# A graph layer and a mixture of experts on one core: prologue reordered, one-hots moved to GpSimd, norms, sums and ranks placed anew

## The chip, the cores and the metric

One core of a Trainium2 chip runs the whole program in one launch. The metric is the device time of one execution in microseconds (us).

## The reference

There are 1250 nodes with 512 features and 41250 edges (sorted by target, each with a weight). The first layer is a graph convolution on the normalised nodes, the second a mixture of 8 experts of which each node uses 2; both add to their input.

```python
x = x + gnn(layernorm(x), ...)
x = x + moe(layernorm(x), ...)
# gnn
msg = (inputs @ W_gcn)[src] * edge_attr[:, None]
h = segment_sum(msg, dst) + b_gcn
return h @ W_fc.T + b_fc
# moe
probs = softmax(xf @ Wr); w, idx = top_k(probs, 2)
h = gelu(xf @ w1); out += g[:, None] * (h @ w2)      # for each expert, with its gates
```

## The kernel before, in words

The program is written engine by engine: each engine has its own list of instructions, in the order of the code, and waits on counting semaphores. SyncE (SP) and ScalarE (ACT) issue plain transfers, GpSimd (POOL) the indirect ones and those that add.

**Prologue.** The nodes lie in 10 tiles of 128, loaded in three parts (tiles 0 to 2, 3 to 5, 6 to 9). TensorE turns each tile (`turn_x`, L1259) and multiplies it by the centred weights (`product_x`, L1269); ScalarE copies the turned tile and the product (L606, L600). The weights are centred by VectorE (L799) with column sums that TensorE makes (L1277). VectorE makes rows of edge data from source, target and weight (L788 to L814), and waits first for all 12 transfers of them (L786). TensorE turns these rows in `turn_edges` (L1244), after node tile 5; ScalarE copies them (`copy_columns`, L621 and L623). VectorE also makes mean and variance of the three parts of the nodes (`stats_x`, L755) and the reciprocal of the deviation (`scale_x`), ScalarE the square root (`prologue_std`). ScalarE scales all ten products by it (L642), after the last part.

**Edge stage.** 324 tiles of 128 edges. A *batch* is 14 tiles: VectorE makes their one-hots (`one_hots`: `one_src` L852, and `key_w` L859; every third batch the factors too, L836 to L841), into a ring of 3, so batch b waits until TensorE has used batch b - 3. There are 24 batches, b = 0 to 23. A *unit* is 7 tiles, half a batch: TensorE multiplies (L1336) into one of three banks, and ScalarE copies the result (`copy_adjacency`, L650); 47 units, v = 0 to 46. A *group* is 3 units: `aggregate` (L1363) needs ScalarE's copies of all three, and is placed after the first unit of the next group. Its result is copied by ScalarE (L656) and put in its window of nodes by `combine` (L1380), with a one-hot of the targets, `one_dst`, that VectorE makes (`target`, L960). There are 16 groups. After 4, 7, 10, 13, 15 and 16 groups VectorE adds the sum (`add_sum`, L929). From complete nodes TensorE makes expert scores (`logits`, L1401) and the second projection (`project`, L1389).

Placed between the batches and units by tables of numbers: `FC_AFTER` (after which unit a node tile is projected), `STATS_AFTER` and `SCALE_AFTER` (in which batch VectorE makes its statistics and its scale), `SUM_AFTER`, `LG_AFTER`. ScalarE's square root `node_std` (L660) and normalisation `node_norm` (L664) stand 2 and 3 units after the projection. The expert weights come in 16 pieces of 512 KB (L453) through 2 buffers: ScalarE makes the high half (`split_high`, L596), VectorE the low half (`split_low`, L919), and piece n is loaded when the low half of piece n - 2 is done.

**Routing, round one.** For the first 6 node tiles VectorE ranks the scores (`choose`, L973 on, in batch 21), TensorE counts positions (`positions`, L1412, after unit 44), VectorE makes slot numbers (`numbers` L1006 on, `slots` L1040 on) and operands for the list (`operands`, L1061 on), TensorE the list of nodes (`list_nodes`, L1426), VectorE its integers (`nodes`, L1088), and which expert each slot tile has (`experts_of`, L1095: all slot tiles in one partition).

**Slot tiles.** Normalised rows are stored to memory (L459), GpSimd gathers 128 of them for a slot tile (L515, when the first 6 tiles of rows are stored and the list is there), and TensorE turns them (L1463) and does up (L1481) and down (L1504); 24 slot tiles. Round two of the routing (the other 4 node tiles) runs beside the first of them. Last, GpSimd fetches each node's two results and VectorE adds them.

Of the kernel before, what the change touches and what calls it, by code (L numbers as in the profile page):

```python
# [60 lines left out]
FC_AFTER = [16, 19, 25, 28, 33, 35, 42, 45]  # L61
LOGITS_AFTER = [3 * e + 4 for e in SUM_ENDS[:4]]
# [29 lines left out]
SUM_AFTER = [copied_after(3 * e + 1) for e in SUM_ENDS[:4]]  # L92
LG_AFTER = [copied_after(v) for v in LOGITS_AFTER[:3]]
TARGET_AFTER = [copied_after(max(3 * g - 2, 0)) for g in range(ALL_GROUPS - 1)]
assert max(SUM_AFTER + LG_AFTER + TARGET_AFTER) < BATCHES
# [76 lines left out]
def gnn_moe_kernel(nc, x, src, dst, ew, w_gcn, b_gcn, w_fc, b_fc, w_r, w1, w2, const, out):  # L172
    ctx = ExitStack()
    with ctx:
# [86 lines left out]
        assert LISTED * (CHUNK_ROWS + 1) * EXPERTS <= 2 * square  # L261
        ended = edge_flat[0:1, 0:LISTED * (CHUNK_ROWS + 1) * EXPERTS].rearrange("p (m k) -> p m k", m=LISTED)
        expert_f = sb("expert_f", [1, SLOT_TILES])
        expert_k = sb("expert_k", [1, SLOT_TILES], I32)
        expert_i = sb("expert_i", [1, SLOT_TILES], I32)
# [54 lines left out]
        LOGIT_OF = [bank[5]] * 4 + [bank[7]] * 2  # L320
# [4 lines left out]
        s_const, s_edges, s_w = sem("const_in"), sem("edges_in"), sem("w_in")  # L325
# [104 lines left out]
        EDGE_DMAS = 3 * (CHUNKS + 1)  # L430
# [3 lines left out]
        def _(sp):  # L434
            sp.wait_ge(s_pad, 1)
            for a, t in ((src, src_i), (dst, dst_i), (ew, w_row)):
                for c in range(CHUNKS):
                    n = CT if c < CHUNKS - 1 else LAST_FULL
                    sp.dma_start(t[0:n, c, :], edge_view(a, c * CT, n)).then_inc(s_edges, 16)  # L439
                sp.dma_start(t[LAST_FULL:LAST_FULL + 1, CHUNKS - 1, 0:REST],  # L440
                             a[FULL_TILES * P:EDGES].rearrange("(t e) -> t e", t=1)).then_inc(s_edges, 16)
# [53 lines left out]
        def _(pool):  # L495
# [9 lines left out]
            for t in range(TILES):  # L505
# [3 lines left out]
                               accum_op=ALU.add).then_inc(s_xb, 16)  # L509

# [70 lines left out]
        def _(act):  # L581
# [44 lines left out]

            for t in range(TILES):
# [9 lines left out]
            prologue_std(1)  # L637
            prologue_std(2)
            act.wait_ge(s_xg, TILES)
            act.wait_ge(s_rstd, len(X_PARTS))  # L640
            for t in range(TILES):
# [29 lines left out]
            for v in range(UNITS):  # L671
# [887 lines left out]
```

## Time and profile before

| | us |
|---|---|
| median of 3 runs | 275.64 |
| lowest, highest | 274.71, 278.34 |
| the profiled execution | 277.79 |
| its span (first to last instruction) | 276.0 |
| mean granted TensorE clock in it, share of full speed | 0.868 |

All times of rows are from the start of the span of that one execution. A row of the timeline that merges several instructions gives the start of the first and the time to the end of the last; in brackets stands how long the engine sat idle before it, and what released it.

### The profile page before, as it was taken

The numbers are of one execution on the slowest core, as the hardware profiler recorded it, in microseconds if no ns is written. First come the engines' busy times: TensorE is split into PE (matmuls) and PEld (weight loads), VectorE is DVE, ScalarE is ACT, GpSimd is POOL, SyncE is SP. The second block draws the span as 40 slices with busy tenths as digits, with TensorE's granted clock in tenths as the row PEclk, the third lists the DMA queues.
The fourth block names the chain that finished last, engine by engine and source line by source line (L and its number), as shares of the span: only waits on it lengthen the run. The fifth ranks groups of instructions, "written<-read, shape, count | busy, mean of one in ns | idle before, by whom it ended". The sixth has DMA issues, their size and how long they took to land.

```text
span 276.0 us, 5243 instructions
## 1 busy us (share of the span) xinstructions
PE 213.7 (77%) x1831; PEld 176.4 (64%) x1831; DVE 179.4 (65%) x405; ACT 116.3 (42%) x242; POOL 53.9 (20%) x63
## 2 busy tenths in 40 slices
PE   0569843999994989769959786799899999999300
PEld 0469742999993978768958544477476777776100
DVE  1192796559899689958994777996235457337314
ACT  3214817326544345334632214454448455554200
POOL 3004034000000000000000042114122573373160
PEclk9968985679998699959997955799999999999955
DMA  6973368404242222312440125334354588786774
GB/s 198 320 206 54 63 106 134 106 7 150 76 143 88 78 77 78 105 49 71 150 162 2 38 64 173 108 115 143 102 180 150 166 273 279 240 268 213 246 223 138
DMA packets 22502, 38.23 MB, mean 139 GB/s; under 512 B 3280, under 2 KB 9366, under 8 KB 22474
## 3 DMA queue, kind: packets, MB, share of 16 engines
q1 hardware_dynamic: 15370, 21.61, 23.1%
q0 software_dynamic: 4960, 14.04, 20.4%
q10 hardware_dynamic: 2144, 2.20, 2.7%
q8 instruction: 18, 0.29, 0.5%
q14 instruction: 10, 0.08, 0.1%
HBM read 26.37 MB, written 11.47 MB: 137 GB/s over the span
## 4 chain that ended last, share of the span: by engine, by line
PE 47%; DVE 30%; ACT 7%; issue 6%; DMA 5%; SPq 2%; POOL 1%; DVEq 0%; ACTq 0%; POOLq 0%
PE bank L1481 10%; PE bank L1363 10%; PE bank L1504 9%; DVE key_w L859 5%; DVE one_src L852 5%; PE bank L1336 4%; DVE stats L755 3%; PE bank L1463 3%; DVE w_h L919 3%; PE bank L1269 3%; DMA edge_in<-in_edge_weight 2%; PE bank L1389 2%; PE bank L1491 2%; DVE xs L936 2%; SPq L439 1%
## 5 line engine op out<-in xcount | busy, mean ns | idle before, releaser
L515 POOL DMA_INDIRECT xt_in<-x_rows,node_i x24 | 23.4, 973 | 163.4 <-DVE node_i L1088 122.2
L1363 PE MATMUL bank<-xg,adj 128*126 128x128 f32 (+1 forms) x320 | 46.9, 311 | 9.4 <-ACT adj L650 9.2
L1363 PEld LDWEIGHTS bank<-xg,adj 128*126 128x126 f32 (+1 forms) x320 | 43.7, 218 | 10.8 <-ACT adj L650 10.6
L1336 PEld LDWEIGHTS bank<-key_w,one_src 128*128 128x128 f16 x648 | 39.8, 116 | 14.2 <-issue 5.5
L1336 PE MATMUL bank<-key_w,one_src 128*128 128x60 f16 x648 | 42.4, 236 | 8.1 <-ACT adj L650 4.7
L1481 PE MATMUL bank<-w_h,xT_h 128*128 x288 | 37.8, 284 | 0.8 <-issue 0.5
L1504 PE MATMUL bank<-w_h,adj 128*128 x144 | 35.4, 382 | 1.5 <-DVE adj L1178 1.3
L1481 PEld LDWEIGHTS bank<-w_h,xT_h 128*128 128x128 f16 x288 | 28.7, 101 | 6.1 <-issue 1.9
L852 DVE TENSOR_TENSOR one_src<-iota_b,edge_b 128x1792 f16<-128x1792 f16 (+1 forms) x24 | 25.3, 1053 | 11.2 <-PE bank L1336 11.1
L650 ACT ACTIVATE adj<-bank 128x420 f32<-128x420 f32 (+1 forms) x47 | 23.9, 519 | 18.5 <-PE bank L1336 18.4
L1178 DVE TENSOR_TENSOR adj<-bank,adj 128x256 f16<-128x256 f32 x24 | 10.2, 424 | 30.3 <-ACT adj L709 30.2
L859 DVE TENSOR_TENSOR key_w<-one_hi,dl_w 128x1680 f16<-128x1680 f16 (+1 forms) x24 | 23.9, 997 | 0.3
L716 ACT ACTIVATE stage<-bank 128x512 f32<-128x512 f32 x24 | 14.3, 597 | 21.8 <-PE bank L1504 21.8
L1504 PEld LDWEIGHTS bank<-w_h,adj 128*128 128x128 f16 x144 | 14.2, 99 | 14.4 <-issue 3.0
L1171 DVE TENSOR_TENSOR xT_h<-bank,xT_h 128x512 f16<-128x512 f32 x24 | 16.5, 689 | 5.8 <-ACT xT_h L696 4.9
L919 DVE SCALAR_TENSOR_TENSOR w_h<-stage,w_h 128x1024 f16<-128x1024 f32 x16 | 19.4, 1210 | 0.3 <-ACT w_h L596 0.3
L656 ACT ACTIVATE part_h<-bank 126x128 f32<-126x128 f32 (+1 forms) x16 | 4.4, 277 | 31.6 <-PE bank L1363 31.6
L1269 PE MATMUL bank<-wgr,xT 128*128 128x136 f32 x80 | 13.4, 319 | 5.4 <-DVE wgr L799 3.6
L1463 PE MATMUL bank<-cst,xt_in 128*128 128x128 f32 x96 | 15.4, 286 | 2.8 <-DVE xT_h L1171 2.5
L596 ACT ACTIVATE w_h<-stage 128x1024 f16<-128x1024 f32 x16 | 16.7, 1046 | 0.4 <-DMA stage<-in_L_ffn_W 0.4
L1389 PE MATMUL bank<-wfcT,hT 128*128 128x512 f32 x20 | 13.9, 784 | 3.0 <-DVE hT L929 3.0
L1269 PEld LDWEIGHTS bank<-wgr,xT 128*128 128x128 f32 x80 | 12.1, 225 | 6.1 <-issue 3.8
(180 smaller groups left out, 280.7 us busy)
## 6 DMA issues: line engine op xcount, KB each, us to landing
stage<-in_L_ffn_W SPq DMA_DIRECT2D x16, 512.0 KB, 3.8
y_slots<-stage SPq DMA_DIRECT2D x24, 256.0 KB, 3.1
xs<-in_L_gnn_b_fc POOLq DMA_DIRECT2D x10, 256.0 KB, 5.8
x_rows<-xn SPq DMA_DIRECT2D x10, 256.0 KB, 4.5
out<-xn SPq DMA_DIRECT2D x9, 256.0 KB
xs<-in_x ACTq DMA_DIRECT2D x2, 768.0 KB, 8.0
xs<-in_x SPq DMA_DIRECT2D x1, 768.0 KB
xt_in<-x_rows,node_i POOLq DMA_INDIRECT x24, 3.9
```

The source lines that it names most:

```text
L515: pool.indirect_dma_start(out=xt_in[:, m % SB, :], out_offset=None, in_=x_rows[0:last_row, :], in_offset=bass.IndirectOffsetOnAxis(ap=node ...
L650: act.activation(o, ADJ[v % len(ADJ)][:, 0:n * KEYS].rearrange("p (t b s) -> p t b s", t=n, s=SPAN), ACT.Copy, scale=1.0 / W_SCALE).then_i ...
L852: dve.tensor_tensor(one_src[:, r, 0:n, :, :], labels(P, n), edges(B_LO, q0, n, P), ALU.is_equal)
L859: dve.tensor_tensor(key_w[:, r, 0:n, :, :, :, :].rearrange("p q h s k u -> p q h (s k) u"), one_hi[:, f:f + n, :, :].rearrange("p q h (o u ...
L919: dve.scalar_tensor_tensor(out=dest[:, 1, :], in0=stage[:, n % 2, :], scalar=WS, in1=dest[:, 0, :], op0=ALU.mult, op1=ALU.subtract).then_i ...
L1269: ins = pe.matmul(bank[2 + t % 2][:, 0:WIDE], xT[:, t % 2, k, :], wgr[:, k, :], start=(k == 0), stop=(k == KD - 1))
L1336: ins = pe.matmul(o, one_src[:, r, q, :, u], key_w[:, r, q, :, :, k, u].rearrange("p h s -> p (h s)"), start=(k == 0), stop=(k == 1))
L1363: ins = pe.matmul(AGG[0:m, 0:HID], adj[:, g % 2, b, 0:m], xg[:, b, 0:HID], start=(b == 0), stop=(b == TILES - 1))
L1389: pe.matmul(FC_OF[t % 2][:, :], hT[:, SLACK + t * P:SLACK + (t + 1) * P], wfcT[:, :], start=True, stop=True).then_inc(s_fc, 1)
L1463: ins = pe.transpose(XT[:, k * P:(k + 1) * P], xt_in[:, m % SB, k * P:(k + 1) * P], ident)
L1481: ins = pe.matmul(HPRE[:, 0:FFN], xT_h[:, m % SB, x_h, k, :], w, start=(i == 0), stop=(i == len(terms) - 1))
L1504: ins = pe.matmul(Y[:, :], hid_h[:, m % SB, h_h, k, :], w, start=(i == 0), stop=(i == len(terms) - 1))
```

## The change

Thirteen edits, all of place, order or engine; the arithmetic is the same.

- The edge data come in 3 transfers for each of source, target and weight (4 before), with a semaphore for each of the three, and VectorE waits for each only where it first uses it.
- VectorE: `stats_x(0)` ahead of the edge rows, the centred weights right after the source's bits, `stats_x(1)` ahead of the turned edge rows, `stats_x(2)` between batches 0 and 1, each `scale_x` earlier.
- ScalarE: `prologue_std` of the first two parts early, `copy_columns` one tile earlier, and the scaling of the products in three parts.
- TensorE: `turn_edges` after tile 4.
- `one_dst` is made by GpSimd, behind its ten transfers that add the bias to the nodes.
- Sums and scores one batch earlier, one group of scores fewer; projections 1 to 3 units later (statistics and scales follow); `node_std` in unit 2b + 1 of the batch b that made the statistics, `node_norm` in unit 2b + 1 of the batch that made the scale.
- `choose` for round one in batch 19, `positions` after unit 40, `numbers` and `slots` in batch 21, `operands` in batch 22, `list_nodes` after unit 46; the instructions behind the last batch in another order.
- `experts_of` holds one slot tile per partition, and TensorE reads an expert from that partition.

```diff
-FC_AFTER = [16, 19, 25, 28, 33, 35, 42, 45]
-LOGITS_AFTER = [3 * e + 4 for e in SUM_ENDS[:4]]
+FC_AFTER = [18, 20, 28, 30, 36, 38, 44, 46]
+LOGITS_AFTER = [3 * e + 5 for e in SUM_ENDS[:3]]
...
-SUM_AFTER = [copied_after(3 * e + 1) for e in SUM_ENDS[:4]]
-LG_AFTER = [copied_after(v) for v in LOGITS_AFTER[:3]]
+SUM_AFTER = [copied_after(3 * e + 1) - 1 for e in SUM_ENDS[:4]]
+LG_AFTER = [copied_after(v) - 1 for v in LOGITS_AFTER]
...
+            pool.wait_ge(s_dval, 1)
+            for g in range(ALL_GROUPS):
+                if g >= 2:
+                    pool.wait_ge(s_comb, g - 1)
+                pool.tensor_scalar(one_dst[:, g % 2, :], iota, dval[:, g:g + 1], None, ALU.is_equal).then_inc(s_odst, 1)
...
                 if t:
                     copy_xg(t - 1)
-                if t == 6:
+                if t == 1:
+                    prologue_std(0)
+                if t == 5:
                     for c in range(CHUNKS):
                         copy_columns(c)
-                if t == 8:
-                    prologue_std(0)
+                if t == 6:
+                    scale_xg(0)
+                if t == 7:
+                    prologue_std(1)
+                if t == 9:
+                    scale_xg(1)
...
-                    if v == FC_AFTER[t] + 2:
+                    if v == 2 * STATS_AFTER[t] + 1:
                         node_std(t)
-                    if v == FC_AFTER[t] + 3:
+                    if v == min(2 * SCALE_AFTER[t] + 1, UNITS - 1):
                         node_norm(t)
...
+            stats_x(0)
-            dve.wait_ge(s_edges, 16 * EDGE_DMAS)
+            dve.wait_ge(s_edges[0], 16 * EDGE_DMAS)
...
-                if c < 2:
-                    stats_x(c + 1)
-                scale_x(c)
+                if c == 0:
+                    scale_x(1)
+                    stats_x(2)
+                if c == 1:
+                    scale_x(2)
...
-                step(dve.tensor_tensor(ended[:, 0:e1 - e0, 0:n],
...
+                step(dve.tensor_scalar(ended[:, 0:n], ends[0:SLOT_TILES, 0:n // EXPERTS, :].rearrange("p c e -> p (c e)"),
+                                       tile, None, ALU.is_lt))
...
-                for g in range(ALL_GROUPS - 1):
-                    if b == TARGET_AFTER[g]:
-                        target(g)
...
-                if b == 21:
+                if b == LG_AFTER[2]:
                     choose(0, EARLY_NODES)
-                if b == BATCHES - 1:
-                    node_logits(3)
-                    node_stats(6)
+                if b == BATCHES - 3:
                     numbers(0)
-                    node_scale(6)
                     slots(0)
-                    target(ALL_GROUPS - 1)
+                if b == BATCHES - 2:
                     operands(0)
...
-                if t == X_PARTS[1][1] - 1:
+                if t == 4:
                     turn_edges()
...
-                if v == 44:
+                if v == 40:
                     positions(0)
+                if v == UNITS - 1:
+                    list_nodes(0)
```

VectorE's list at the start of the edge rows (`w_h` is scratch space there, `wgr` the centred weights, `rows` the edge rows). Before:

```order
L788 TENSOR_SCALAR w_h<-edge_in 126x384
L789 TENSOR_SCALAR w_h<-edge_in 126x384
L790 TENSOR_TENSOR rows<-edge_in 126x384
L792 TENSOR_TENSOR w_h<-edge_in,cst 126x384
L794 TENSOR_TENSOR start_rel<-edge_in,cst 126x3
L795 CAST rows<-w_h 126x384
L796 CAST rows<-w_h 126x384
L797 TENSOR_SCALAR w_h<-rows 126x384
L799 SCALAR_TENSOR_TENSOR wgr<-bank,wgr 128x544
```

The same place in the change:

```order
L775 BN_STATS stats<-xs 128x6 x3
L778 BN_AGGR mv<-stats 128x2 x3
L809 TENSOR_SCALAR w_h<-edge_in 126x384
L810 TENSOR_SCALAR w_h<-edge_in 126x384
L812 SCALAR_TENSOR_TENSOR wgr<-bank,wgr 128x544
L815 CAST rows<-w_h 126x384
L816 CAST rows<-w_h 126x384
L818 TENSOR_TENSOR rows<-edge_in 126x384
```

The centred weights moved from ninth to third of the edge instructions, and the first part's statistics went ahead of all of them.

ScalarE's list at its first two second-round norms (`adj` is a unit's copy, `part_h` a group's, `std` and `xn` the root and the normalisation of a node tile, `w_h` the high half of a piece of weights). Before, from unit 18's root on:

```order
L660 ACTIVATE std<-mv,cst 128x1
L650 ACTIVATE adj<-bank 128x7x10x6
L664 ACTIVATE xn<-xs,nmr,rstd 128x512
L596 ACTIVATE w_h<-stage 128x1024
L650 ACTIVATE adj<-bank 128x7x10x6 x2
L656 ACTIVATE part_h<-bank 126x128
L660 ACTIVATE std<-mv,cst 128x1
```

In the change, from unit 25's root on:

```order
L680 ACTIVATE std<-mv,cst 128x1
L670 ACTIVATE adj<-bank 128x7x10x6 x2
L676 ACTIVATE part_h<-bank 126x128
L684 ACTIVATE xn<-xs,nmr,rstd 128x512
L680 ACTIVATE std<-mv,cst 128x1
L606 ACTIVATE w_h<-stage 128x1024
L670 ACTIVATE adj<-bank 128x7x10x6 x2
L684 ACTIVATE xn<-xs,nmr,rstd 128x512
```

The root moved from unit 18 to unit 25 and the normalisation from unit 19 to unit 27; a piece of weights now stands between the copies of units 27 and 28.

VectorE's list late in the edge stage, from batch 21 on in the change (`n_i` is the first instruction of `numbers`). Before, it stands behind the last batch (the two one-hots of 256 and 240 columns):

```order
L852 TENSOR_TENSOR one_src<-iota_b,edge_b 128x256
L859 TENSOR_TENSOR key_w<-one_hi,dl_w 128x240
L929 TENSOR_TENSOR hT<-bank,hT 128x290
L960 TENSOR_SCALAR one_dst<-cst,dval 128x128
L953 TENSOR_TENSOR lg<-bank,xg 128x16
L936 TENSOR_TENSOR xs<-bank,xs 128x512
L755 BN_STATS stats<-xs 128x6
L758 BN_AGGR mv<-stats 128x2
L1006 TENSOR_SCALAR n_i<-bank 128x8
```

In the change:

```order
L876 TENSOR_TENSOR one_src<-iota_b,edge_b 128x1792
L883 TENSOR_TENSOR key_w<-one_hi,dl_w 128x1680
L962 TENSOR_TENSOR xs<-bank,xs 128x512
L775 BN_STATS stats<-xs 128x6
L778 BN_AGGR mv<-stats 128x2
L945 SCALAR_TENSOR_TENSOR w_h<-stage,w_h 128x1024
L1027 TENSOR_SCALAR n_i<-bank 128x8
```

The slot numbers moved ahead of the last two batches, and `one_dst` is gone from this list.

## Rows read from the trace of the kernel before

**Rows 1.** The page's first part: busy time of each engine.
```profile
PE 213.7 (77%) x1831; PEld 176.4 (64%) x1831; DVE 179.4 (65%) x405; ACT 116.3 (42%) x242; POOL 53.9 (20%) x63
```
**Rows 2.** A stretch: length, busy of PE, PEld, DVE, ACT, POOL, granted clock, DMA, GB/s.
```profile
16.00:22.00 6.00, 5.73 (x26) 5.76 (x27) 5.79 (x14) 1.18 (x4) 0.00 (x0) 0.50 0.46 151
```
**Rows 3.** Timeline of VectorE in the prologue: start, us, engine, line, instruction.
```profile
12.80 0.36 DVE L788 TENSOR_SCALAR w_h<-edge_in 126x384 int32<-126x384 int32 x1 [7.13 <-DMA edge_in<-in_edge_weight]
...
15.40 0.72 DVE L799 SCALAR_TENSOR_TENSOR wgr<-bank,wgr 128x544 f32<-128x544 f32 x1
...
19.76 0.55 DVE L814 TENSOR_REDUCE bad<-edge_in 126x1 f32<-126x384 f32 x1
...
30.01 1.09 DVE L852 TENSOR_TENSOR one_src<-iota_b,edge_b 128x1792 f16<-128x1792 f16 x1
```
**Rows 4.** Timeline of TensorE from the prologue to the first slot tile.
```profile
16.27 2.15 PE L1269 MATMUL bank<-wgr,xT 128*128 128x136 f32 x8 [3.63 <-DVE wgr L799]
...
25.68 1.46 PE L1244 MATMUL bank<-cst,rows 126*128 126x126 f32 x12
...
47.64 4.60 PE L1363 MATMUL bank<-xg,adj 128*126 128x128 f32 x20
...
68.75 2.46 PE L1363 MATMUL bank<-xg,adj 128*126 128x128 f32 x20
...
73.72 2.46 PE L1363 MATMUL bank<-xg,adj 128*126 128x128 f32 x20
...
79.99 2.46 PE L1363 MATMUL bank<-xg,adj 128*126 128x128 f32 x20
...
89.69 4.53 PE L1363 MATMUL bank<-xg,adj 128*126 128x128 f32 x20 [3.73 <-ACT adj L650]
...
119.39 4.63 PE L1363 MATMUL bank<-xg,adj 128*126 128x128 f32 x20 [3.70 <-ACT adj L650]
...
165.69 1.06 PE L1463 MATMUL bank<-cst,xt_in 128*128 128x128 f32 x4
...
170.49 2.44 PE L1481 MATMUL bank<-w_h,xT_h 128*128 x12
```
**Rows 5.** Timeline of ScalarE: the first normalisation, the last piece of weights.
```profile
87.47 0.81 ACT L664 ACTIVATE xn<-xs,nmr,rstd 128x512 f32<-128x512 f32 x1 [2.80 <-DVE nmr L765]
...
137.65 1.06 ACT L596 ACTIVATE w_h<-stage 128x1024 f16<-128x1024 f32 x1 [0.36 <-DMA stage<-in_L_ffn_W]
```
**Rows 6.** Timeline of VectorE in the edge stage: a batch, the ranking, the slot numbers.
```profile
103.34 0.68 DVE L936 TENSOR_TENSOR xs<-bank,xs 128x512 f32<-128x512 f32 x1
...
104.89 1.19 DVE L919 SCALAR_TENSOR_TENSOR w_h<-stage,w_h 128x1024 f16<-128x1024 f32 x1
106.00 1.08 DVE L852 TENSOR_TENSOR one_src<-iota_b,edge_b 128x1792 f16<-128x1792 f16 x1
...
107.94 1.03 DVE L859 TENSOR_TENSOR key_w<-one_hi,dl_w 128x1680 f16<-128x1680 f16 x1
...
136.80 0.55 DVE L973 TENSOR_TENSOR edge_in<-lg 128x384 f32<-128x384 f32 x1
...
140.41 1.09 DVE L852 TENSOR_TENSOR one_src<-iota_b,edge_b 128x1792 f16<-128x1792 f16 x1
...
150.67 0.13 DVE L1006 TENSOR_SCALAR n_i<-bank 128x8 int32<-128x8 f32 x1
...
154.59 0.16 DVE L764 RECIPROCAL rstd<-std 128x1 f32<-128x1 f32 x1 [1.51 <-ACT std L660]
...
157.25 0.29 DVE L960 TENSOR_SCALAR one_dst<-cst,dval 128x128 f32<-128x128 f32 x1
```
**Rows 7.** Transfers by line, the last number us to landing, from the page's sixth part.
```profile
stage<-in_L_ffn_W SPq DMA_DIRECT2D x16, 512.0 KB, 3.8
...
x_rows<-xn SPq DMA_DIRECT2D x10, 256.0 KB, 4.5
```
**Rows 8.** Timeline of GpSimd, the longest instruction that is no transfer.
```profile
1.87 1.23 POOL L503 MEMSET hT<- 128x1350 f32 x1
```

More of the change, by code:

```diff
@@ L91 @@
 SETUP_AFTER = copied_after(UNITS_IN + 1)
-SUM_AFTER = [copied_after(3 * e + 1) for e in SUM_ENDS[:4]]
-LG_AFTER = [copied_after(v) for v in LOGITS_AFTER[:3]]
-TARGET_AFTER = [copied_after(max(3 * g - 2, 0)) for g in range(ALL_GROUPS - 1)]
-assert max(SUM_AFTER + LG_AFTER + TARGET_AFTER) < BATCHES
+SUM_AFTER = [copied_after(3 * e + 1) - 1 for e in SUM_ENDS[:4]]
+LG_AFTER = [copied_after(v) - 1 for v in LOGITS_AFTER]
+assert max(SUM_AFTER + LG_AFTER) < BATCHES
 assert all(LG_AFTER[i] >= SUM_AFTER[i] for i in range(3))
@@ L435, in _ @@
             sp.wait_ge(s_pad, 1)
[L436 to L439, printed above, removed]
+            for i, (a, t) in enumerate(((src, src_i), (dst, dst_i), (ew, w_row))):
+                sp.dma_start(t[:, 0:CHUNKS - 1, :],
+                             a[0:(CHUNKS - 1) * CT * P].rearrange("(c t e) -> t c e", c=CHUNKS - 1, e=P))\
+                    .then_inc(s_edges[i], 16)
+                sp.dma_start(t[0:LAST_FULL, CHUNKS - 1, :], edge_view(a, (CHUNKS - 1) * CT, LAST_FULL))\
+                    .then_inc(s_edges[i], 16)
                 sp.dma_start(t[LAST_FULL:LAST_FULL + 1, CHUNKS - 1, 0:REST],
-                             a[FULL_TILES * P:EDGES].rearrange("(t e) -> t e", t=1)).then_inc(s_edges, 16)
+                             a[FULL_TILES * P:EDGES].rearrange("(t e) -> t e", t=1)).then_inc(s_edges[i], 16)
             sp.wait_ge(s_pad, 2)
@@ L625, in copy_columns, with scale_xg @@
                                scale=W_SCALE).then_inc(s_ecol, 1)
+            def scale_xg(i):
+                act.wait_ge(s_rstd, i + 1)
+                if i == 0:
+                    act.wait_ge(s_xg, 3)
+                for t in range(*X_PARTS[i]):
+                    act.wait_ge(s_xg, t + 1)
+                    act.activation(xg[:, t, 0:HID], xg[:, t, 0:HID], ACT.Copy, scale=rstd[:, t:t + 1]).then_inc(s_xgs, 1)
             for t in range(TILES):
@@ L630, in _ @@
                     copy_xg(t - 1)
[L631 removed]
+                if t == 1:
+                    prologue_std(0)
+                if t == 5:
                     for c in range(CHUNKS):
                         copy_columns(c)
[L634 to L635 removed]
+                if t == 6:
[4 more added lines that the diff above has]
+                    scale_xg(1)
             copy_xg(TILES - 1)
[L637 removed]
             prologue_std(2)
[L639 to L642 removed]
+            scale_xg(2)
             def copy_adjacency(v):
@@ L804, in _ @@
             step(dve.tensor_tensor(ok_win[:, :, :], clip[:, :, :], rel[:, :, :], ALU.is_equal))
+            scale_x(0)
+            dve.wait_ge(s_edges[2], 16 * EDGE_DMAS)
             dve.tensor_scalar(clip[:, :, :], w_row[:, :, :], -W_MAX, W_MAX, ALU.max, ALU.min)
```

88 lines of the change are left out of this document (42 added, 46 removed).

## Prediction

> **What bounds the kernel now.** The page's first part comes first [rows 1]: TensorE is busy 77% of the span and VectorE 65%, so no engine is full, and what the end waits for are the hand-overs between them. Next I cut the span by TensorE's granted clock [rows 2]: from 16 to 22 us it is 0.50, the lower of its two levels (1.2 GHz of 2.4), while TensorE is nearly always busy, and this follows a pause. The timelines of VectorE and TensorE then show which pauses there are. VectorE sits idle 7.13 us until the last edge transfer lands at 12.80, and centres the weights only at 15.40 [rows 3]; for these TensorE waits 3.63 us [rows 4]. Later TensorE stops twice for 3.7 us ahead of an aggregation, at 89.69 and 119.39, both times for ScalarE's copies, and each time the aggregation takes 4.5 to 4.6 us instead of the 2.46 of an undisturbed one [rows 4]: a pause is paid for twice. ScalarE is not slow there, it waits too: its first normalisation sat 2.80 us for VectorE's scale [rows 5], and the copies stand behind it. From 170.49 on TensorE runs slot tiles in an unchanged order, so the change is worth what it moves that first up-projection.
>
> The markers below are the starts of aggregation 0 (47.64), 6 (89.69) and 10 (119.39) and of the first up-projection (170.49) [rows 4].
>
> **Stage 1, to aggregation 0: 10.9 us less.** The statistics of the first nodes, about 2.2 us, go into VectorE's idle time before 12.80 and cost nothing. TensorE was free for the centred weights at 16.27 - 3.63 = 12.64; now the centring waits only for TensorE's column sums, which were done then, so it runs at about 12.3 to 13.0 and the product starts at 13.1. That takes 3.1 us off a pause of 3.63, and the half clock behind it should not come: eight matmuls in 1.1 us and not 2.15. TensorE then reaches `turn_edges` at 19.3 (one node tile earlier as well). VectorE's rows were done at 20.3, 7.5 us after 12.80; without the source's bits (0.6), which now precede the centring, and with a reciprocal (0.15), they follow the centring's start by 7.1: 19.4. So `turn_edges` starts at 19.5 and not 25.68, and the first one-hots, 4.33 later as before, at 23.9 and not 30.01. From there to aggregation 0 it was 17.6 us. Now one of the two statistics between the batches is gone (it lies in VectorE's wait for the turned rows), and six of ten scalings are done earlier. One new wait comes: `scale_x(1)` waits about 1.0 for ScalarE, which has copies and three scalings ahead of that root. Batch 0 (2.5), the wait, four tiles' statistics (2.8) and batch 1 with its first and last small instructions (3.7) make 10.0, four scalings 1.2, and three copies with a unit 1.6: 12.8. Aggregation 0 starts at 36.7. The three saved transfers, 1.3 us of SyncE, I put at nothing, since VectorE no longer waits for the last one; bounds 0 and -1.3.
>
> **Stage 2, to aggregation 6: 8.4 us less.** Undisturbed, a group takes 73.72 - 68.75 = 4.97 us, and one with a score and a projection 79.99 - 73.72 = 6.27 [rows 4]. Six groups with two projections, one score and the set-up of the second layer (1.3) are 33.7 us; before it was 42.05. The difference is work at the lower clock (aggregation 0 alone: 4.60 where 2.46 is undisturbed), the pauses around it and the last pause of 3.73, whose cause, ScalarE behind the norm, is moved away: by its own order VectorE has the scale long before ScalarE asks for it in unit 27. Eight or nine batches of 2 to 4 us, by the parts in [rows 6], are some 27 us of VectorE, so TensorE sets the pace. Aggregation 6 starts at 70.4.
>
> **Stage 3, to aggregation 10: 0.4 us less.** TensorE's work is 4 x 4.97 + 2.3 = 22.2 us (29.7 before). But a new ring of waits stands here. VectorE's scale in batch 13 needs ScalarE's root, now behind the copy of unit 25, so VectorE stops some 3.5 us at about 76. After it come a statistics (1.55), batch 14's one-hots (1.95), a scale (0.26) and the low half of a piece of weights (1.1) [rows 6]: 5 us later, and only then piece 10 is loaded. A piece takes 3.8 us to land [rows 7], and ScalarE needs it in unit 27, ahead of the copies of units 28 and 29. Before, the last such wait was 0.36 us [rows 5]. From unit 25 that makes 13 us to these copies, against 9.5 us of TensorE's work: TensorE stops 3.5, then runs one aggregation at the lower clock (2.2), and loses about 1.4 in small waits. 29.3 in all; aggregation 10 starts at 99.7.
>
> **Stage 4, to the first up-projection: 2.5 us more.** VectorE sets the pace. ScalarE, held by piece 13, gives the root of node tile 2 at 107.3. Then on VectorE: scale and statistics 1.9; batch 19 with factors, 2.9, scores, scale and low half 1.6, and the ranking 140.41 - 136.80 = 3.6 [rows 6]; batch 20 with low half 3.1; batch 21 with statistics and low half 4.6; 0.7 of waiting for the positions, which stand behind aggregation 12 (late, and at the lower clock, for piece 14); numbers and slots 157.25 - 150.67 - 1.51 - 0.27 = 4.8 [rows 6]; batch 22's one-hots 2.5: 132.9. Then unit 44, a projection at the lower clock and unit 45, 3.5; aggregation 14 and its copy 2.6; on ScalarE a root, two normalisations and a copy 2.3: 141. The sixth tile of rows is stored, 4.5 [rows 7], and gathered, 4.7, so the first slot tile is turned at 150 (165.69 before, when the list of nodes came last), and up starts at 153.3, 17.2 us earlier. Positions, ranks and list of round two keep their distance to it.
>
> **GpSimd's one-hots.** VectorE is rid of 16 x 0.2, which the list above already leaves out. GpSimd has no such instruction in the trace: its clearing of 128x1350 took 1.23 us [rows 8] and VectorE's own one-hot 0.29 [rows 6], so one costs 0.3 to 1.2; I take 0.35, the row nearest in size. It lies beside other work, since a group is 5 us. What it may cost is VectorE's time. Nothing in the trace shows both engines computing at once, so the bounds are 0 and, for the nine groups in which VectorE sets the pace, 9 x 0.35 = 3.2: I take 1.6. By the Trainium skill (SBUF — State Buffer, Who interferes with whom) a VectorE instruction with two SBUF inputs and a GpSimd instruction that reads SBUF exclude each other for the whole instruction, whichever starts first; no row here shows it. By that the upper end holds, and it is a rival below.
>
> **Small edits at nothing.** `experts_of(1)` loses 1.3 us on VectorE, beside slot tiles in which TensorE sets the pace (0 to -1.3). TensorE reads an expert with as many instructions as before.
>
> **The sum.** -10.9 - 8.4 - 0.4 + 2.5 + 1.6 = -15.6. The profiled execution took 277.79 (span 276.0 and 1.8 around it): 262.2. It stands 2.15 above the median of the runs, 275.64; with that off, 260.0.
>
> **Rivals.**
> - *The weights don't hold ScalarE.* If VectorE is a batch further ahead than I count, the pieces land in time, as before. Then stage 3 is 22 to 24 us, of which VectorE's list in stage 4 takes nothing back: 6 us more gain, 254. For it: the 0.36 of before. Against it: the new wait of VectorE comes just ahead.
> - *GpSimd and VectorE exclude each other.* VectorE's one-hots leave it hardly a gap, and each GpSimd instruction holds it for its own length and once more for what it then waits: 16 x 0.5 = 8 us instead of 1.6, 266.
> - *A slow GpSimd one-hot.* As long as the clearing, 1.23 us, and all of it lost to VectorE in all 16 groups, it would be 20 us: 278, no gain. From 1.43 us each on (22.8 us) the kernel is over 2% slower, 281 and more. For it: no row bounds it better. Against it: 128 columns, not 1350.
> - *The prologue's lead gets lost* because TensorE falls to the lower clock between batches 0 and 2, as it did: 3 us more, 263.
>
> **How the numbers follow.** The forecast and the lost lead together 0.53, with a range of their own of 256 to 265; weights that don't hold 0.20; the exclusion 0.19; a slow one-hot 0.08, of which 0.05 ends within 2% (270.1 to 281.2, about what a measurement of this kernel tells from no change) and 0.03 above. So faster 0.92, same 0.05, slower 0.03. The range goes from 253, which takes in the first rival, to 268, which takes in the second.
>
> **What would show it.** Right: the product at 13, `turn_edges` near 19.5, aggregation 0 near 37, aggregation 6 near 70 with no pause ahead of it; VectorE idle for `std` in batch 13; ScalarE idle for a piece of weights in units 27 and 34, and TensorE for ScalarE's copies after it; the first turn of a slot tile 5 us after the store of the sixth tile of rows. Wrong: aggregation 0 after 42, which would break stage 1; no wait of ScalarE for weights (the first rival); VectorE's one-hots longer than 1.1 us (the second); `one_dst` over 1 us, or `combine` waiting for GpSimd.

## The result, and the profile after

| | before | changed |
|---|---|---|
| median (lowest to highest), us | 276.99 (274.71 to 280.39) | 267.34 (266.58 to 268.77) |
| ratio, 95% interval | | 0.968 (0.959 to 0.978) |
| the profiled execution, its span, us | 277.79, 276.0 | 268.77, 266.5 |
| mean granted clock of TensorE | 0.868 | 0.892 |

Faster, by 9.65 us between the medians; the forecast was 15.6 less, 260.0. (Medians here and below are over all runs, while a ratio leaves disturbed, slower runs out, so the two can differ by about 1 per cent; of `prologue_alone` only 264.03 and 267.46 were undisturbed, against 274.62 to 277.87 of the kernel before beside it.) The changed kernel was not timed beside the experiments, so against it differences under about 1% are read from the markers of the traces.

The page's first part of the changed kernel, as [rows 1]:

```profile
PE 210.7 (79%) x1831; PEld 174.8 (66%) x1831; DVE 174.6 (66%) x388; ACT 116.2 (44%) x242; POOL 73.5 (28%) x79
```

Busy shares tell nothing of the gain; the markers do. VectorE in the prologue, as [rows 3]:

```profile
9.57 0.33 DVE L809 TENSOR_SCALAR w_h<-edge_in 126x384 int32<-126x384 int32 x1
...
12.77 0.72 DVE L812 SCALAR_TENSOR_TENSOR wgr<-bank,wgr 128x544 f32<-128x544 f32 x1 [2.60 <-PE bank L1290]
...
19.39 0.55 DVE L838 TENSOR_REDUCE bad<-edge_in 126x1 f32<-126x384 f32 x1
...
24.39 1.09 DVE L876 TENSOR_TENSOR one_src<-iota_b,edge_b 128x1792 f16<-128x1792 f16 x1
```

The first edge row starts at 9.57 (12.80 before), the centring at 12.77 (15.40), the last edge row at 19.39 (19.76), the first one-hots at 24.39 (30.01). TensorE, as [rows 4]:

```profile
13.64 1.51 PE L1282 MATMUL bank<-wgr,xT 128*128 128x136 f32 x8
...
20.02 1.50 PE L1257 MATMUL bank<-cst,rows 126*128 126x126 f32 x12
...
33.97 0.95 PE L1349 MATMUL bank<-key_w,one_src 128*128 128x60 f16 x14 [1.69 <-DVE edge_w L892]
...
36.44 4.60 PE L1376 MATMUL bank<-xg,adj 128*126 128x128 f32 x20
...
46.13 3.59 PE L1376 MATMUL bank<-xg,adj 128*126 128x128 f32 x20
...
74.47 2.43 PE L1376 MATMUL bank<-xg,adj 128*126 128x128 f32 x20
...
95.90 4.28 PE L1376 MATMUL bank<-xg,adj 128*126 128x128 f32 x20 [2.65 <-ACT adj L670]
...
103.54 2.46 PE L1376 MATMUL bank<-xg,adj 128*126 128x128 f32 x20
...
126.28 4.45 PE L1376 MATMUL bank<-xg,adj 128*126 128x128 f32 x20 [5.52 <-ACT adj L670]
...
154.81 0.60 PE L1477 MATMUL bank<-cst,xt_in 128*128 128x128 f32 x4
...
159.89 2.74 PE L1496 MATMUL bank<-w_h,xT_h 128*128 x12
```

The same four markers as in the prediction: aggregation 0 at 36.44, 6 at 74.47, 10 at 103.54, the first up-projection at 159.89. The pause ahead of aggregation 6 is gone; one of 5.52 ahead of aggregation 12 is new. What TensorE waits for there is ScalarE, and what ScalarE and VectorE wait for is this (the view of waits: us in total, times, longest):

```profile
DVE rstd L784 <- ACT std L680: 15.5, 8, 4.1
```

```profile
ACT w_h L606 <- DMA stage<-in_L_ffn_W: 15.2, 6, 5.3
...
ACT std L680 <- DVE mv L778: 6.1, 4, 2.5
```

Before, the last wait of ScalarE for a piece of weights was 0.36 [rows 5]. Cut by stage, with the experiments of the next section (us, each row from its one profiled execution, the median from all runs; the last but one column is from the first up-projection to the end of the span):

| | aggregation 0 at | 0 to 6 | 6 to 10 | 10 to first up | to the end | median |
|---|---|---|---|---|---|---|
| before | 47.64 | 42.05 | 29.70 | 51.10 | 105.5 | 276.99 |
| forecast (and 1.6 for GpSimd) | 36.7 | 33.7 | 29.3 | 53.6 | 105.5 | 260.0 |
| changed | 36.44 | 38.03 | 29.07 | 56.35 | 106.6 | 267.34 |
| prologue_alone | 37.09 | 39.55 | 30.82 | 52.56 | 105.6 | 269.02 |
| old_prologue | 47.77 | 38.15 | 29.07 | 56.74 | 104.8 | 278.13 |
| warm_gap | 36.68 | 35.50 | 29.12 | 56.22 | 106.4 | 264.85 |
| targets_on_vector | 37.04 | 35.60 | 28.86 | 57.10 | 105.8 | 266.70 |
| third_buffer | 37.18 | 35.60 | 25.80 | 52.16 | 107.4 | 260.14 |
| low_half_first | 36.76 | 38.17 | 28.72 | 52.89 | 105.8 | 263.73 |
| std_earlier | 36.38 | 38.16 | 22.86 | 47.88 | 106.5 | 252.98 |
| root_earliest | 36.83 | 38.13 | 23.95 | 50.53 | 105.3 | 256.71 |
| early_root_targets_on_vector | 36.50 | 38.19 | 23.15 | 50.64 | 106.8 | 254.85 |
| all_three | 36.76 | 35.54 | 22.18 | 49.12 | 106.0 | 251.88 |
| ranks_later | 36.23 | 34.38 | 22.19 | 47.67 | 106.1 | 250.21 |
| first_tile_ahead | 36.70 | 35.29 | 22.20 | 46.86 | 106.8 | 250.10 |

### The profile page after: what moved, and what is told of

Its sections match the earlier page's. It is cut to its first block, busy times and chain, and to the rows that moved or that the text cites. A ratio compares the mean times of both kernels' runs of the same rounds, so it can differ in the third digit from the quotient of the medians.

```text
span 266.5 us, 5241 instructions
## 1 busy us (share of the span) xinstructions
PE 210.7 (79%) x1831; PEld 174.8 (66%) x1831; DVE 174.6 (66%) x388; ACT 116.2 (44%) x242; POOL 73.5 (28%) x79
## 3 DMA queue, kind: packets, MB, share of 16 engines
q1 hardware_dynamic: 15328, 21.61, 23.9%
## 4 chain that ended last, share of the span: by engine, by line
PE 52%; DVE 21%; ACT 9%; DMA 8%; issue 6%; POOL 1%; ACTq 1%; POOLq 0%; DVEq 0%
PE bank L1376 13%; PE bank L1496 9%; PE bank L1519 9%; PE bank L1349 8%; PE bank L1477 3%; DMA stage<-in_L_ffn_W 3%; DMA wgr<-in_L_ffn_Wr 3%; DVE stats L775 2%; PE bank L1402 2%; DVE w_h L945 2%; PE bank L1282 2%; PE bank L1506 2%; DVE one_src L876 2%; ACT adj L670 2%; ACT w_h L606 1%
## 5 line engine op out<-in xcount | busy, mean ns | idle before, releaser
L1376 PE MATMUL bank<-xg,adj 128*126 128x128 f32 (+1 forms) x320 | 48.5, 318 | 10.4 <-ACT adj L670 10.2
L1376 PEld LDWEIGHTS bank<-xg,adj 128*126 128x126 f32 (+1 forms) x320 | 45.5, 225 | 11.6 <-ACT adj L670 11.5
L1349 PE MATMUL bank<-key_w,one_src 128*128 128x60 f16 x648 | 43.2, 235 | 4.2 <-DVE key_w L883 1.9
L519 POOL TENSOR_SCALAR one_dst<-cst,dval 128x128 f32<-128x128 f32 x16 | 20.7, 1436 | 87.3 <-PE bank L1393 87.3
L525 POOL DMA_INDIRECT xt_in<-x_rows,node_i x24 | 22.9, 953 | 56.6 <-PE bank L1477 39.6
L670 ACT ACTIVATE adj<-bank 128x420 f32<-128x420 f32 (+1 forms) x47 | 23.9, 522 | 18.1 <-PE bank L1349 18.0
L1191 DVE TENSOR_TENSOR adj<-bank,adj 128x256 f16<-128x256 f32 x24 | 10.2, 424 | 31.4 <-ACT adj L729 29.2
L876 DVE TENSOR_TENSOR one_src<-iota_b,edge_b 128x1792 f16<-128x1792 f16 (+1 forms) x24 | 25.5, 1063 | 5.0 <-PE bank L1349 4.8
L883 DVE TENSOR_TENSOR key_w<-one_hi,dl_w 128x1680 f16<-128x1680 f16 (+1 forms) x24 | 24.1, 1003 | 0.3
L606 ACT ACTIVATE w_h<-stage 128x1024 f16<-128x1024 f32 x16 | 16.8, 1049 | 15.2 <-DMA stage<-in_L_ffn_W 15.2
L945 DVE SCALAR_TENSOR_TENSOR w_h<-stage,w_h 128x1024 f16<-128x1024 f32 x16 | 19.5, 1219 | 0.1
L716 ACT ACTIVATE xT_h<-bank 128x512 f16<-128x512 f32 x24 | 14.4, 599 | 3.5 <-PE bank L1477 3.4
L723 ACT ACTIVATE adj<-bank 128x256 f32<-128x256 f32 x24 | 9.2, 384 | 15.2 <-PE bank L1496 15.2
```

The lines of the kernel that those rows point to most:

```text
L519: pool.tensor_scalar(one_dst[:, g % 2, :], iota, dval[:, g:g + 1], None, ALU.is_equal).then_inc(s_odst, 1)
L525: pool.indirect_dma_start(out=xt_in[:, m % SB, :], out_offset=None, in_=x_rows[0:last_row, :], in_offset=bass.IndirectOffsetOnAxis(ap=node ...
L606: act.activation(dest[:, 0, :], stage[:, n % 2, :], ACT.Copy, scale=WS).then_inc(s_whi, 1)
L670: act.activation(o, ADJ[v % len(ADJ)][:, 0:n * KEYS].rearrange("p (t b s) -> p t b s", t=n, s=SPAN), ACT.Copy, scale=1.0 / W_SCALE).then_i ...
L876: dve.tensor_tensor(one_src[:, r, 0:n, :, :], labels(P, n), edges(B_LO, q0, n, P), ALU.is_equal)
L883: dve.tensor_tensor(key_w[:, r, 0:n, :, :, :, :].rearrange("p q h s k u -> p q h (s k) u"), one_hi[:, f:f + n, :, :].rearrange("p q h (o u ...
```

## The experiments

**The two halves of the change.** `prologue_alone` is the kernel before with the prologue's edits only (the hunks of SyncE's edge transfers, `scale_xg`, `stats_x`, `scale_x` and `turn_edges`); `old_prologue` is the changed kernel with exactly these taken back, as here:

```diff
-                if t == 4:
+                if t == X_PARTS[1][1] - 1:
                     turn_edges()
```

> The kernel before with the prologue's edits alone (the three-transfer edge data and their semaphores, VectorE's and ScalarE's order ahead of the third batch, the edge turning after tile 4); the edge stage, its tables, the one-hots of the targets and the routing are those of before. Nothing left out. Theory D (the change's stage 2 and stage 4 cancel: later roots give back what the later projections brought, so the prologue is the whole net gain): 264 to 269, that is 8 to 13 us under before. Rival (a quicker start is taken back by the pauses ahead of aggregations 6 and 10 that before has): 271 to 275. Other rival (the edge stage of before is better than that of the change): under 262.

> The changed kernel with the prologue of before, so the change's edge stage, GpSimd's one-hots and the new order of the routing alone. Nothing left out. Theory D: within 3 us of the kernel before, in either direction, with VectorE's waits for the root (3 to 4 us each) and ScalarE's waits for weights as in the changed kernel. Rival (the two halves of the change are each worth half): 4 to 6 us under before.

Measured: 269.02 (264.03 to 269.81) against 278.99 for the prologue alone, for which no ratio is on record; 278.13 against 278.99, ratio 1.006 (1.002 to 1.010), for the rest alone. Theory D holds: the prologue is the whole net gain. The table says how: the prologue brings 10.6 at aggregation 0. The rest gives 3.9 in stage 2 with the old prologue (38.15 for 42.05) and 0.6 in stage 3, and takes 5.6 in stage 4. Up to the first up-projection the stages of `old_prologue` are those of the changed kernel to 0.4 us: with the rest in place, the prologue's edits move aggregation 0 and hardly anything behind it. The rest has other sizes behind the new prologue: the changed kernel against `prologue_alone` gains 1.5 in stage 2 and 1.8 in stage 3 and loses 3.8 in stage 4. In sum over the three stages it loses 1.1 behind the old prologue and 0.5 behind the new.

**Where stage 2 lost.** `warm_gap` fills TensorE's wait of 1.69 ahead of 33.97 with matmuls that nobody reads (seven in the code, fourteen in the trace). That wait ends with the last piece of edge columns, which VectorE makes behind batch 1, and between batches 0 and 1 stand the four tiles' statistics:

```profile
27.61 2.44 DVE L775 BATCH_NORM_STATS2 stats<-xs 128x6 f32<-128x512 f32 x4
...
33.66 0.26 DVE L892 SCALAR_TENSOR_TENSOR edge_w<-bank,edge_w 128x126 f16<-128x126 f32 x1
```

The filling:

```diff
+                if v == 2:
+                    for _ in range(7):
+                        pe.matmul(HT[:, 0:P], ident, ident, start=True, stop=True)
                 edge_unit(v)
```

> The changed kernel with seven matmuls of 128x128 more (identity by identity, into a bank that is free then) between TensorE's units 1 and 2, where it waits 1.69 us for VectorE's second batch. They compute nothing that is used. Theory A (the forecast missed 4.3 us of stage 2 because TensorE stood still just ahead of aggregation 0 and ran it at the lower clock): aggregation 0 takes under 3.3 us in place of 4.60, aggregation 6 starts 2.5 to 4 us earlier than 74.47, and the whole is 1.5 to 4 us under the changed kernel (267.3), about 264. Rival: VectorE paces stages 3 and 4 anyway, so aggregation 6 is earlier and the end is not: 267 within 1 us. Second rival: the pause is not what takes the clock, and the aggregation stays at 4.6.

The changed kernel's stretches around the pause (columns as [rows 2]; the granted clock is the third number from the end):

```profile
31.00:34.00 3.00, 1.31 (x24) 1.14 (x22) 2.93 (x8) 0.51 (x3) 2.99 (x5) 1.00 0.52 79
34.00:36.40 2.40, 1.80 (x28) 1.54 (x28) 2.40 (x3) 2.40 (x8) 2.40 (x3) 0.67 0.91 144
36.40:41.00 4.60, 4.60 (x23) 4.59 (x22) 4.57 (x8) 1.25 (x2) 2.00 (x1) 0.50 0.67 106
```

TensorE is busy 1.31 of 3 us, and then the clock falls to the lower level: it is 1.00 from 34.0 to 34.8, 0.52 from 34.8 to 35.6, and 0.50 in all of aggregation 0, which starts at 36.44. With the filling:

```profile
32.35 1.80 PE L1446 MATMUL bank<-cst 128*128 128x128 f32 x14
...
36.68 2.44 PE L1376 MATMUL bank<-xg,adj 128*126 128x128 f32 x20
...
43.84 3.58 PE L1376 MATMUL bank<-xg,adj 128*126 128x128 f32 x20
```

Measured: 264.85, ratio 0.953 (0.949 to 0.957); aggregation 6 at 72.18, 2.3 earlier, just under the 2.5 to 4 expected, and the first up-projection 2.4 earlier, so that stages 3 and 4 took nothing back. Theory A holds for aggregation 0: it took 2.44 in all four runs with the filling, and 3.50 to 4.60 in the eight that have this pause unfilled. What that is worth in the stage is less sure: `targets_on_vector` and `third_buffer` have no filling and took 35.60 too, with aggregation 0 at 3.50 and 3.65 and aggregation 1 at 2.46. Aggregation 1 still ran at the lower clock in three of the four filled runs, and why it does is open: in `warm_gap` TensorE was busy in all of 36.4 to 42.0 at a granted clock of 1.00, and from 42.8 to 46.0, busy throughout as well, the clock was 0.50, with no pause between. In `ranks_later`, which has the same filling, both aggregations took 2.44 and 2.46, and the stage 34.4: that is what it takes at the full clock.

**The root.** In the changed kernel VectorE's scale in batch 13 stands still for ScalarE's root of unit 25, and that in batch 19 for the root of unit 37 (a third one, in batch 18, for 3.93):

```profile
84.11 0.16 DVE L784 RECIPROCAL rstd<-std 128x1 f32<-128x1 f32 x1 [4.10 <-ACT std L680]
...
119.51 0.16 DVE L784 RECIPROCAL rstd<-std 128x1 f32<-128x1 f32 x1 [3.38 <-ACT std L680]
```

and ScalarE for a piece of weights, two units behind that first root and again ahead of aggregation 12:

```profile
93.96 1.06 ACT L606 ACTIVATE w_h<-stage 128x1024 f16<-128x1024 f32 x1 [5.28 <-DMA stage<-in_L_ffn_W]
...
124.75 1.06 ACT L606 ACTIVATE w_h<-stage 128x1024 f16<-128x1024 f32 x1 [5.34 <-DMA stage<-in_L_ffn_W]
```

Between the two stands the low half of a piece, which VectorE makes behind its wait and which frees the buffer:

```profile
88.99 1.22 DVE L945 SCALAR_TENSOR_TENSOR w_h<-stage,w_h 128x1024 f16<-128x1024 f32 x1
...
119.79 1.22 DVE L945 SCALAR_TENSOR_TENSOR w_h<-stage,w_h 128x1024 f16<-128x1024 f32 x1
```

Each time ScalarE starts 3.74 or 3.75 after its end (90.21 to 93.96, 121.01 to 124.75), which is the 3.7 that a piece takes to land in this run. `std_earlier` moves only the root, two units; `root_earliest` four (`- 3`):

```diff
-                    if v == 2 * STATS_AFTER[t] + 1:
+                    if v == 2 * STATS_AFTER[t] - 1:
                         node_std(t)
```

> The changed kernel with ScalarE's square root of the second layer two units earlier (unit 2b - 1 in place of 2b + 1, b the batch of the statistics). Theory B (VectorE's wait for the root in batch 13 delays the low half of a piece of weights, and that piece then holds ScalarE and TensorE): VectorE's longest wait for the root falls from 4.1 us to under 1.5, ScalarE's waits for pieces from 15.2 us in sum to under 8, and the whole is 2 to 5 us under 267.3, about 263. Rival (the pieces are late by the ring of two buffers itself, whatever VectorE does): VectorE's wait goes, ScalarE's waits for pieces stay over 12 us, and the time stays within 1 us.

> The changed kernel with the root two units earlier again than in the run with the earlier root (unit 2b - 3). Theory B says that the place of the root decides which engine waits for which: at 2b + 1 VectorE waited (up to 4.1 us), at 2b - 1 nobody waited long (253.0 in all). At 2b - 3 ScalarE should meet the root 1 to 3 us before VectorE has the statistics, and hold the copies that TensorE needs: 1 to 6 us over 253.0, with ScalarE's waits for the variance over 4 us in sum. Rival (the earlier the better, since VectorE's lead is what counts): 251 or less.

Measured: `std_earlier` 252.98, ratio 0.911 (0.907 to 0.916), against 0.968 for the change: six instructions of 0.3 us, moved by two units, are worth more than the whole change. Its waits:

```profile
DVE rstd L784 <- ACT std L680: 0.9, 3, 0.4
```

```profile
ACT w_h L606 <- DMA stage<-in_L_ffn_W: 7.0, 6, 2.3
```

15.5 became 0.9, and 15.2 became 7.0, while ScalarE's wait for the variance hardly grew (6.7 for 6.1). `root_earliest` took 256.71, ratio 0.930 (0.924 to 0.936): VectorE still doesn't wait, but ScalarE does, for the variance, with the copies behind it:

```profile
ACT std L680 <- DVE mv L778: 19.4, 7, 7.6
```

Theory B holds, with more than it expected (14.4 us for 2 to 5): of the three places of the root that were run, one lets neither engine wait long; the change put the root two units behind it, and two units ahead of it cost 3.7.

**By which way the root costs.** `third_buffer` takes the weights out of the ring, `low_half_first` cuts the link from the scale to the low half inside a batch:

```diff
-                if n >= 2:
-                    sp.wait_ge(s_split, n - 1)
+                if n == 2:
+                    sp.wait_ge(s_xg_ps, TILES)
+                if n >= 3:
+                    sp.wait_ge(s_split, n - 2)
```

```diff
                 if b >= CHUNKS:
                     one_hots(b)
+                if b in LOW_AFTER:
+                    split_low(LOW_AFTER.index(b))
...
-                if b in LOW_AFTER:
-                    split_low(LOW_AFTER.index(b))
```

> The changed kernel with a third buffer for the pieces of weights (the prologue's space for the turned nodes, free from 30 us on), so that piece n is loaded when the low half of piece n - 3 is done. Theory B: ScalarE's waits for pieces, 15.2 us in sum, fall under 3, the pauses of TensorE of 4.28 ahead of 96 and of 5.52 ahead of 126.28 fall under 2, and the whole is 3 to 6 us under 267.3, about 263. Rival (VectorE's own list paces stages 3 and 4, the pieces only fill what would be a wait for VectorE): the waits for pieces go, TensorE waits for VectorE's one-hots in their place, and the time stays within 1 us.

> The changed kernel with VectorE's low half of a piece of weights right behind the one-hots of its batch, ahead of the statistics and the scale (of which the scale is what waits for the root). The root stays where the change put it. The runs so far: an earlier root takes 14.4 us off, a third buffer alone 7.2. Theory B in two parts: one half of the loss comes by the weights (root late, so low half late, so piece late), the other by VectorE's lead that the wait for the root eats directly. Then this edit, which cuts only the first link, brings about what the third buffer did: 259 to 263, with VectorE's waits for the root still 10 us or more in sum and ScalarE's waits for pieces under 10 (15.2 before). Rival (the low half now waits for ScalarE's high half, and VectorE's wait only moves there): 266 to 270.

`third_buffer`: 260.14, ratio 0.935 (0.931 to 0.940), more than the 3 to 6 us expected. ScalarE's waits for pieces fell to 2.9 us (1.1 for the two old buffers, 1.8 for the third), VectorE's for the root were 10.7, and TensorE's pauses for ScalarE ahead of an aggregation (10.2 in the changed kernel) gave way to shorter ones for VectorE's one-hots (6.3 in sum, 1.9 in the changed kernel). (The 4.28 of its expectation is the length of aggregation 9; the pause ahead of that was 2.65.) In stages 3 and 4, where `std_earlier` gains 14.7, it gains 7.5. So about half of the loss comes by the weights; that the other half is VectorE's lost lead follows by subtraction and is not shown by itself. `low_half_first`: 263.73, ratio 0.950 (0.943 to 0.957), VectorE's waits 12.2, ScalarE's for pieces 11.7. Neither expectation holds. By place in the program the link is cut, but VectorE works in order, so a wait in one batch delays the low half of the next just the same: order alone doesn't separate the two ways.

**GpSimd.** `targets_on_vector` and `early_root_targets_on_vector` give `one_dst` back to VectorE, with the late and the early root:

```diff
-            for g in range(ALL_GROUPS):
-                if g >= 2:
-                    pool.wait_ge(s_comb, g - 1)
-                pool.tensor_scalar(one_dst[:, g % 2, :], iota, dval[:, g:g + 1], None, ALU.is_equal).then_inc(s_odst, 1)
...
+                for g in range(ALL_GROUPS - 1):
+                    if b == TARGET_AFTER[g]:
+                        target(g)
```

> The changed kernel with the sixteen one-hots of the targets on VectorE again, at the places of the kernel before. Nothing left out. Theory C (GpSimd's one-hots cost VectorE next to nothing, GpSimd is the one that waits): VectorE has 16 x 0.29 us more, of which in the stretch that it paces some 9 x 0.2 to 0.29 reach the end: 1 to 3 us over 267.3. Rival (the two engines exclude each other at VectorE's cost): 16 x 0.5 come back and 16 x 0.25 go: 2 to 4 us under 267.3. A third: the time stays within 1 us, as pieces of weights set the pace.

> The earlier root (2b - 1) with the one-hots of the targets on VectorE again. With the late root this move made no difference (266.7 and 267.3). Theory C: there VectorE waited anyway; with the early root VectorE is the engine that paces stage 4, so 16 x 0.29 us on it show in part: 1 to 3 us over 253.0. Rival (GpSimd's reads cost VectorE as much as it saves): within 0.8 us of 253.0.

Late root: 266.70, ratio 0.961 (0.957 to 0.965), not to be told from the changed kernel; the third case. Early root: 254.85, ratio 0.920 (0.912 to 0.927) against 0.911 (0.907 to 0.916): 1.9 us more by the medians, as theory C has it, with intervals that overlap, and a first up-projection 3.2 later. As far as this tells, the edit is worth something only where VectorE doesn't wait anyway. From the changed kernel's GpSimd timeline, two of the sixteen:

```profile
44.80 0.60 POOL L519 TENSOR_SCALAR one_dst<-cst,dval 128x128 f32<-128x128 f32 x1 [6.40 <-PE bank L1393]
50.89 2.08 POOL L519 TENSOR_SCALAR one_dst<-cst,dval 128x128 f32<-128x128 f32 x1 [5.49 <-PE bank L1393]
```

At 44.80 VectorE stood still; at 50.89 it made one-hots until 52.6, and GpSimd took 1.5 us longer. VectorE's two one-hots and its low halves are 25.5, 24.1 and 19.5 us in sum (before 25.3, 23.9 and 19.4), 0.5 us in all beside the sixteen.

**All together.** `all_three` has the early root, the third buffer and the filling. `ranks_later` adds to it (`add_sum` of the fourth window a batch earlier, `list_nodes` behind the last aggregation):

```diff
-                if b == BATCHES - 3:
-                    numbers(0)
-                    slots(0)
-                if b == BATCHES - 2:
-                    operands(0)
+            numbers(0)
+            slots(0)
+            operands(0)
             node_stats(6)
```

> The changed kernel with the earlier root (2b - 1), the third buffer for pieces of weights and the seven filling matmuls together. In the run with the earlier root ScalarE still waited 7.0 us for pieces, and TensorE 2.09 and 1.37 us ahead of aggregations 10 and 12, which then ran at the lower clock (4.63 each, 2.17 too much). Theory: these go (2.09 + 1.37 + 4.3 = 7.8, of which VectorE's own list gives back a part), and the filling brings 2.3: 244 to 249. Rival (VectorE paces stage 4 once the weights don't): 249 to 252.

> The run with earlier root, third buffer and filling (251.9), with VectorE's slot numbers, slots and operands of round one behind the last batch's one-hots and not in batches 21 and 22, the sum over the fourth window in batch 21 in place of 22, and TensorE's list of nodes behind the last aggregation. In that run TensorE stood 6.48 us for the sum at 123.85, behind VectorE's 4.8 us of slot numbers and a batch of one-hots, while ScalarE and GpSimd had nothing late. Theory (VectorE's order paces stage 4 once weights and roots don't): that wait falls under 1.5 us, the last aggregation starts 4 to 6 us earlier, the list of nodes now comes later and gives back 2 to 3: 247 to 250. Rival (VectorE's whole list up to the list of nodes is the bound, in whatever order): the list is ready at the same time, 250.5 to 253. Second rival (the list comes later and holds the first gather): over 253.

(Counted from 0 as in the table, the two aggregations that `all_three`'s expectation calls 10 and 12 are 11 and 13.) `all_three`: 251.88, ratio 0.910 (0.904 to 0.917), not to be told from `std_earlier`. The rival holds: no wait for weights is left, and TensorE stands for VectorE instead:

```profile
123.85 0.77 PE L1398 MATMUL bank<-one_dst,part_h 126*128 126x128 f32 x2 [6.48 <-DVE hT L960]
```

`ranks_later`: 250.21, ratio 0.903 (0.898 to 0.908). That wait is gone, and the last aggregation starts at 124.03 instead of 132.41; but the list is later, the first gather waits for it:

```profile
130.88 1.09 POOL L530 DMA_INDIRECT xt_in<-x_rows,node_i  x1 [12.56 <-DVE node_i L1114]
```

and of 8.4 us only 2.4 are left at the first turn (136.13 for 138.51). Theory and rival are not told apart by the time, which lies between them; that VectorE's whole list is nearly the bound in either order is likely, not shown.

**The first slot tile.** `first_tile_ahead` is `ranks_later` with node tile 8 behind the first slot tile on both engines:

```diff
-            for t in (7, 8):
-                node_std(t)
-                node_norm(t)
+            node_std(7)
+            node_norm(7)
...
                     if i == 0:
-                        node_std(9)
-                        node_norm(9)
+                        for t in (8, 9):
+                            node_std(t)
+                            node_norm(t)
```

> The run with the later ranks (250.2), with ScalarE's high half of the first slot tile ahead of node tile 8's root and norm, and VectorE's low half ahead of that tile's scale. There the first up-projection stood 4.34 us after the first turn (5.08 in the changed kernel, 3.4 in the forecast), as ScalarE did the root and norm of tile 8 first, which waited for VectorE. Theory of the forecast (the time is what moves the first up-projection): turn to up falls to 2.8 to 3.6 and the whole by 0.8 to 1.5, 248.7 to 249.4. Rival (VectorE's ranks of round two, which TensorE meets behind the first up-projection, are the bound there): turn to up falls as much, TensorE's wait for the ranks (0.96 us) grows by the same, and the time stays within 0.6 of 250.2.

250.10, ratio 0.905 (0.899 to 0.911): no change that the times show, though they spread over 2.6 us. The stretch from the first turn of a slot tile to the first up-projection fell from 4.34 to 3.60, TensorE's wait for the ranks of round two grew from 0.96 to 1.37, about half of what the rival said, and what stage 4 gains (0.8) is lost behind it (0.7). The rival's time holds, its cause in part.

## Why the prediction missed the size

The sign held and the time lay in the range; the forecast was 7.3 us too low, 6.6 in the profiled execution (262.2 there).

- **Stage 1, -10.9: right to 0.3.** -11.2. The product (13.64 for 13.1), `turn_edges` (20.02 for 19.5) and the first one-hots (24.39 for 23.9) each came 0.5 later than the working had them, and the way from there to aggregation 0 took 12.05 for 12.8, so two small errors cancel. The pause of 1.69 lies in it.
- **Stage 2, -8.4: the step that failed.** -4.0. The term counted undisturbed groups from aggregation 0 on. The wait that VectorE's four tiles of statistics put between batches 0 and 1 was in the list, but only as a time to wait, not as a pause for which TensorE then pays at the lower clock: 4.60 - 2.46 = 2.14 in aggregation 0. Another 3.59 - 2.46 = 1.13 went in aggregation 1, for no pause that the runs could name. Both aggregations had been slow in the kernel before too (4.60 and 3.65), and the working took both at 2.46. The loss stood among the rivals as the lost lead, at 3 us, and was folded into the forecast's chance without moving its time. `warm_gap` shows the clock's part in aggregation 0 (no run moved the statistics), and `ranks_later` the whole stage: 34.4 at the full clock, against 33.7 counted; of the remaining 0.7, 0.4 is the last group with its score and projection, 6.69 where 6.27 was assumed.
- **Stage 3, -0.4: right, and for the reason given.** -0.6. VectorE stopped 4.10 for the root in batch 13 (3.5 forecast), ScalarE 5.28 for the piece, TensorE 2.65 for ScalarE (3.5 forecast), and then aggregation 9 took 4.28. `std_earlier` without that wait takes 22.9, the 22 to 24 of the first rival. That rival's condition (VectorE a batch further ahead) was not met, and one line of the change decided it.
- **Stage 4, +2.5: mis-sized.** +5.2. VectorE did set the pace, and its list was counted rightly but for one wait. The root of node tile 2 came 7.7 after aggregation 10 (7.6 forecast). From there the forecast had 25.6 to the end of batch 22's one-hots, and it took 28.3 (111.28 to 139.61): the next root, in batch 19, was again waited for, 3.38 at 119.51, where "scores, scale and low half 1.6" held no wait; the 0.7 for the positions didn't come. Then aggregation 14 took 0.8 longer to start (4.3 for 3.5); the first turn of a slot tile came 2.7 sooner behind it (10.9 for 13.6); and from there to the first up-projection it took 5.1 for 3.3, since ScalarE had tile 8's norm first, which by `first_tile_ahead` costs little or nothing at the end. With the root early the whole stage takes 47.9.
- **GpSimd, +1.6: too much.** About 0.5 on VectorE. (The 16 x 0.2 of which VectorE was to be rid should read 16 x 0.29 by [rows 6]; the sum does not use it.) The price of one (0.35) was too low as well: 0.60 alone, 1.44 in the mean of the sixteen, over the 1 us that the prediction named as a sign against it; but no `combine` waited for it. VectorE's one-hots did pass 1.1 us, the sign of the second rival, but by 0.1 at most. By the Trainium skill (SBUF — State Buffer, Who interferes with whom) a VectorE instruction with two SBUF inputs contends with a GpSimd instruction that reads SBUF, for ports that are an exclusive lock, and the order of issue decides who blocks. The trace agrees that they meet (0.60 alone, 2.08 beside two one-hots), but not that either may lose: GpSimd paid up to 1.7 us at a meeting, and no instruction of VectorE beside it was longer than its like by more than about 0.1, where one held for a whole GpSimd instruction would have lost 0.6. The measurement decides here. The rival of 266, built on VectorE paying, is close to the measured time by chance alone.
- **Behind the first up-projection, unchanged: 1.1 more.** In the fourteen executions of the table this part is 104.8 to 107.4 long, with hardly a change in its code, so no cause can be read from 1.1.

In the profiled execution: -0.3 + 4.3 - 0.2 + 2.8 + 1.1 - 1.6 + 0.5 (outside the span) = 6.6.

## What to carry to other kernels

Look for the place of an instruction that two in-order engines hand to each other (statistics, root, scale): here one of three places left neither waiting long. To find it, work out from the trace at which unit the giver is done and in which batch the taker asks; two units late cost 14 us here, two units early 3.7. In a forecast, count such a wait at every place where the pair recurs, and count a pause of TensorE with the lower clock behind it. And work taken off an engine that has waits left may bring nothing, as the one-hots here with the late root.

## What the runs showed of the hardware

- Eight executions had the same pause of 1.7 us ahead of aggregation 0. Five of them ran it in 4.60 us and aggregation 1 in 3.6 to 3.7, three in 3.50 to 3.68 and aggregation 1 in 2.46: what one pause costs at the lower clock differed by 2 us. In `targets_on_vector`, one of the three, the clock was back at 1.00 from 39.6 us on, in the changed kernel from 42.0 on, and there it fell again to 0.50 by 45.2.
- A one-hot of 128x128 took GpSimd 0.60 us, twice VectorE's 0.29 [rows 6], and up to 2.27 beside VectorE's one-hots and low halves, while these one-hots grew from 1.09 to at most 1.18.
